# Local attention: three split products of the output projection accumulate in one 256-column PSUM range

**Profile.** How to read it: one execution, slowest core, us unless ns; L and a number is a source line. 1 busy time by engine, 2 the same in 40 slices (tenths; PEclk the granted TensorE clock), 3 DMA queues, 4 the chain that set the end, 5 groups by cost and what they waited for, 6 DMA issues and landing times. The chain is left out here.

```text
span 1696.6 us, 37158 instructions
## 1 busy us (share of the span) xinstructions
PE 1530.4 (90%) x13956; PEld 1399.4 (82%) x13956; DVE 1002.0 (59%) x1895; ACT 834.8 (49%) x1484; POOL 391.2 (23%) x430
## 2 busy tenths in 40 slices
PE   7999999999999999999999986999999968899750
PEld 6999999999899999999999975888888868767640
DVE  4555555555555465455555551789899963554437
ACT  5564654546546455454554631555555533521533
POOL 1111111011011111101101101444444420150657
PEclk9999999999999999999999986999999998755775
DMA  6101101110110110110010017222222114300447
GB/s 215 34 1 32 31 5 26 31 31 0 31 31 0 31 31 0 31 31 24 7 31 25 0 38 183 70 69 68 72 78 75 60 57 137 114 13 2 144 135 244
DMA packets 105309, 94.85 MB, mean 56 GB/s; under 512 B 17792, under 2 KB 103216, under 8 KB 105264
## 3 DMA queue, kind: packets, MB, share of 16 engines
q1 hardware_dynamic: 103728, 90.04, 18.1%
q0 software_dynamic: 1536, 4.20, 0.8%
HBM read 71.15 MB, written 23.07 MB: 56 GB/s over the span
## 5 line engine op out<-in xcount | busy, mean ns | idle before, releaser
L373 PE MATMUL a_ps_out<-a_wvo,a_mix_hi 128*128 128x512 f32 x1024 | 370.8, 397 | 0.9
L615 DVE TENSOR_TENSOR a_mix_lo<-a_ps_mix,a_mix_hi 128x512 fp32r<-128x512 f32 x256 | 175.3, 690 | 228.2 <-ACT a_mix_hi L494 227.2
L419 PE MATMUL a_ps_qk<-a_xT_hi,a_wqk_hi 128*128 128x256 f32 x1024 | 298.3, 291 | 2.5 <-POOL a_xT_lo L289 2.4
L419 PE MATMUL a_ps_qk<-a_xT_hi,a_wqk_lo 128*128 128x256 f32 x1024 | 290.1, 283 | 0.0
L419 PE MATMUL a_ps_qk<-a_xT_lo,a_wqk_hi 128*128 128x256 f32 x1024 | 289.7, 283 | 0.0
L375 PE MATMUL a_ps_out<-a_wvo,a_mix_lo 128*128 128x256 f32 x1024 | 288.4, 282 | 0.0
L466 ACT ACTIVATE carried<-a_ps_qk 128x512 f32<-128x512 f32 x256 | 152.8, 597 | 257.8 <-PE a_ps_qk L419 255.2
L494 ACT ACTIVATE a_mix_hi<-a_ps_mix 128x512 fp32r<-128x512 f32 x256 | 152.4, 595 | 189.1 <-PE a_ps_mix L359 189.1
L373 PEld LDWEIGHTS a_ps_out<-a_wvo,a_mix_hi 128*128 128x128 f32 x1024 | 193.4, 189 | 40.8 <-DVE a_y_and_res L627 3.6
L297 POOL TENSOR_TENSOR a_x_hl<-carried,a_x_hl 64x1024 fp32r<-64x1024 f32 x32 | 77.2, 2412 | 541.2 <-ACT a_x_hl L508 541.1
L419 PEld LDWEIGHTS a_ps_qk<-a_xT_hi,a_wqk_hi 128*128 128x128 f32 x1024 | 196.3, 192 | 5.0 <-issue 2.7
(11 more groups left out here) (263 smaller groups left out, 3254.8 us busy)
## 6 DMA issues: line engine op xcount, KB each, us to landing
carried<-x SPq DMA_DIRECT2D x32, 256.0 KB, 4.1
results<-l_zeros SPq DMA_DIRECT2D x16, 512.0 KB, 3.8
a_xT_raw<-xT SPq DMA_DIRECT2D x16, 256.0 KB, 3.6
a_y_and_res<-x SPq DMA_DIRECT2D x16, 256.0 KB, 2.7
x<-a_y_and_res SPq DMA_DIRECT2D x16, 256.0 KB, 2.2
l_x_nat<-x SPq DMA_DIRECT2D x16, 256.0 KB, 3.0
l_x_res<-x SPq DMA_DIRECT2D x16, 256.0 KB, 2.7
x<-l_y SPq DMA_DIRECT2D x16, 256.0 KB, 2.2
```

Source lines behind the costliest of these rows:

```text
L373: pe.matmul(ps_out[:, p, :, :], mix_hi[:, j % RING, hp, :], wvo[:, k, :, :], start=start, stop=False)
L419: last = pe.matmul(dst, w, v[:, c, :], start=(n == 0), stop=(n == 3 * KC - 1))
L615: dve.tensor_tensor(lo, src, hi, ALU.subtract).then_inc(mix_lo_done, 1)
```

**Timings so far.**

| what | value |
|---|---|
| three runs | 1700.36, 1703.14, 1698.76 us |
| profiled execution | 1698.33 us, its span 1696.6 us |
| TensorE matmuls busy, whole span | 1530.4 us (90%), 13956 instructions |
| VectorE busy | 1002.0 us (59%), 1895 instructions |
| ScalarE busy | 834.8 us (49%) |
| from 270 to 600 us: TensorE, VectorE, ScalarE busy | 324.47, 181.27, 175.27 of 330 us |
| granted TensorE clock from 70 to 900 us | 1.00 |

**Task.**

```python
# x: (64 batches, 64 tokens, 256), 16 heads of 128
q, k, v = x @ Wq, x @ Wk, x @ Wv              # per head
scores  = einsum('bhqd,bhkd->bhqk', q, k) * 128 ** -0.5 + mask
attn    = softmax(scores)
out     = einsum('bhqk,bhkd->bhqd', attn, v)  # heads side by side
x       = layernorm(x + out @ Wo)             # then the other two sublayers
```

**Modification.** Of each head pair's output products, the one of 512 columns (high mix by the high and the low matrix) becomes two of 256 columns, both with the same stationary `mix_hi`, and both accumulate into the left half of the bank, where the third product already goes. The right half stays unused. VectorE's second addition in `residual` goes, and the two semaphores of the additions become one.

```diff
             def load_xres(u):
 
                 if not (isinstance(u, int) and u == 0):
-                    sp.wait_ge(left_added, PAIRS * u)
+                    sp.wait_ge(x_added, PAIRS * u)
...
                 if half == 0 and j % (2 * KC) == 0 and not first:
-                    pe.wait_ge(right_added, PAIRS * (unit - 1) + p + 1)
+                    pe.wait_ge(x_added, PAIRS * (unit - 1) + p + 1)
                 for hp in range(HP):
...
-                    pe.matmul(ps_out[:, p, :, :], mix_hi[:, j % RING, hp, :], wvo[:, k, :, :],
-                              start=start, stop=False)
+                    pe.matmul(ps_out[:, p, 0, :], mix_hi[:, j % RING, hp, :], wvo[:, k, 0, :], start=start, stop=False)
+                    pe.matmul(ps_out[:, p, 0, :], mix_hi[:, j % RING, hp, :], wvo[:, k, 1, :], start=False, stop=False)
                     last = pe.matmul(ps_out[:, p, 0, :], mix_lo[:, j % RING, hp, :], wvo[:, k, 0, :],
                                      start=False, stop=stop)
...
             def residual(unit, p, first):
 
-                n = PAIRS * unit + p + 1
                 if p == 0:
...
-                dve.tensor_tensor(y[:, p, :], ps_out[:, p, 0, :], x_res[:, p, :], ALU.add).then_inc(left_added, 1)
-                dve.wait_ge(left_added, n)
-                dve.tensor_tensor(y[:, p, :], ps_out[:, p, 1, :], y[:, p, :], ALU.add).then_inc(right_added, 1)
+                dve.tensor_tensor(y[:, p, :], ps_out[:, p, 0, :], x_res[:, p, :], ALU.add).then_inc(x_added, 1)
 
             def moments(unit, p):
 
                 n = PAIRS * unit + p + 1
-                dve.wait_ge(right_added, n)
+                dve.wait_ge(x_added, n)
```

More of the change, by code:

```diff
@@ L155, in local_attention @@
         proj_done = sem("proj_done")
-        left_added = sem("left_added")
-        right_added = sem("right_added")
+        x_added = sem("x_added")
         stats_done = sem("stats_done")
```

**Effect.** About level: a run takes 0.38% less time than it did.

The changed kernel took 1693.76 us (median of seven runs, 1691.05 to 1696.1) against 1700.36 us before: ratio 0.9962, 95% interval 0.995 to 0.9974, so 4.4 to 8.5 us less. The profiled execution took 1696.1 us, the slowest of its seven; the one of before took 1698.33 us, less than any of the seven runs of before beside it (1698.38 to 1703.14 us). So the two spans (1694.4 and 1696.6 us) show less of the difference than the medians do, and what follows compares stretches.

A forecast was written before the change was run, and what follows sets the result against it. The prediction took TensorE to bound the kernel where the change acts, in local attention. A 3.6 us gain from waits against a 2.6 us loss from added matmuls left one microsecond, unresolved; with a possible slowdown: 1701 us, range 1695 to 1709.

The forecast's parts named there:

- The wait of TensorE: Before a new unit's first output, TensorE waits for the second addition's end: 3.6 us in 14 waits, which should go.
- the larger wait: TensorE's wait for the mix's low part, 11.8 us, comes before the residual in VectorE's order and stays.
- The cost of the third matmul: Local attention's output products: three matmuls take 0.3525 us against 0.350 a pair, about 2.6 us more over 1024 head pairs.
- The stronger slowdown: Triples advancing like query and key projections, 0.360 us each: 10.2 us more, near 1707 us; slower by over 0.3%: 0.25.
- almost none of VectorE's 13.6 us: VectorE loses 32 additions of 424 ns, 13.6 us in all, almost none of it on the path.

**Why the prediction was wrong.**

The prediction set a gain of 3.6 us against a loss of 2.6 us and forecast no measurable change, 1701 us within 1695 to 1709. The kernel came out at 1693.76 us, below that range and 6.6 us faster than before. Two terms of the sum failed: the loss, which the runs do not show, and the end of the sublayer, which the sum leaves out.

**The main cause of the gain is VectorE's second addition, not the products.** With that addition left out and the 512-column product kept, the kernel took 1692.91 us; with the three 256-column products and an addition of the same cost put back, it took 1701.71 us; before, it took 1700.68 us beside these runs.

**The wait of TensorE: right in place, and nearly in size.** The prediction said that TensorE waits for the end of the second addition before a new unit's first output product, 3.6 us in 14 waits, and that this goes. It went from the list of waits. A fifteenth wait, in the last unit, which the profile lists under "issue" with 0.3 us, went as well, and the 15 steps that held these waits became 4.0 us shorter in all. Moving the first token pair's two additions into VectorE's idle time, with everything else as before, gave 3.4 us (1697.3 against 1700.68 us, 1.9 to 4.9 by the interval). It was also right that the larger wait, 11.8 us for the mix's low part, stays: it measured 11.9 us.

**The cost of the third matmul: the term that was mis-sized, 2.6 us in the sum and nothing clear of scatter in the runs.** The prediction took 0.350 us for a pair of a 512- and a 256-column product from four pairs in one stretch and 0.1175 us for a 256-column matmul from four mixes, and multiplied a difference of 0.0025 us by 1024. This holds for most head pairs, but not for all: in the changed kernel four triples (three 256-column products each) took 1.37 us (400.96 to 402.33) in one group and 1.41 us (402.80 to 404.21) in the next. Over the 806 distances between the first products of neighbouring head pairs from 60 to 990 us the median is 353 ns with triples and 351 ns with pairs in the kernel without the second addition, close to the prediction's figures. But 159 of the triples took only 340 to 343 ns, which brings their mean to 350.8 ns, against 351.5 ns with pairs. Why these were faster no run shows. Whole steps say the same: where nothing but the products differs, the second step of a unit, both kernels took 30.35 us. Fourteen such steps took 424.8 us before and 424.9 us after, and 425.0 us with pairs and no second addition, so the growth is not the triples'. The stronger slowdown that the prediction allowed for, 0.360 us a triple as the projections advance, did not come either.

The times bound it less closely: with the second addition put back, the kernel with triples took between 0.7 us less and 2.4 us more than before, so a cost of a microsecond is not excluded. In the profiled executions the two kernels with triples reached the first scores at 44.64 us, the three with pairs at 43.65 to 44.17 us. One execution of each does not show whether that comes from the triples.

The Trainium skill, "TensorE: Matmul & The Clock Gate", section "Wait — 56ns, not 53.3ns?", puts a fixed cost of about 2.5 ns on each matmul at the high clock, an estimated 2.6 us for 1024 more. The steps of this stream do not show it in sum, and the measurement decides.

**The end of the sublayer: left out of the sum.** The prediction said that almost none of VectorE's 13.6 us (32 second additions of 424 ns) is on the path, and counted nothing but the wait. Two of the 32 second additions are on it whole, those of the last unit, because the next sublayer's first load waits for the store behind them and TensorE waits for that load. From the last product to the store's issue it was 5.59 us before and 4.30 after: 0.92 us are the two additions, and 0.36 us a gap of VectorE that goes with them, for a reason that no run shows. The three kernels with a second addition had 5.57 to 5.59 us, the two without it 4.30.

**The sum.** 4.0 us of waits and 1.3 us at the end are 5.3 us, inside the measured 4.4 to 8.5 us. Where the 1.3 us up to the median difference come from is not shown, nor the 2.5 us up to the 7.8 us that the kernel without the second addition gained. In the profiled execution the last step of local attention was 1.0 us shorter (28.63 against 29.63 us), but that is not the change's: the kernel without the second addition, just as fast, had 29.48 there, and the one with triples and the addition put back 29.70. In that step the granted clock fell to its lower level (1.2 GHz) while TensorE waited 5.0 us for VectorE's part of the softmax; its mean from 988 to 1010 us was 0.77 after, and 0.69 before and in the other three kernels. The next sublayer's first load was issued 5.05 us earlier than before (1021.00 and 1026.05), and in the last sublayer 2.4 us of the lead were gone again in that execution. From the second sublayer's last store to the end it took 302.8 us, against 300.4 before. The kernel with both additions and the first pair's moved took 302.7 there, so that this stretch was long does not come from the change alone. Whether the change shifts it at all stays open.

**What to carry to other kernels.**

When several accumulated products are read by one engine and added there, look at what waits for the last read: an accumulation that saves a read is worth the waits behind it, here 5.3 us by the traces, and not the 13.6 us of the reader's busy time. Look at the place where the loop ends too: work that hides in every turn of it stands in the open in the last. And a difference of a few nanoseconds a matmul, taken from a handful of neighbouring starts, should be read over whole steps before it is multiplied by a thousand.

**What the runs showed of the hardware.**

- In this fp32r stream, in which every matmul brings its own weight load, splitting 1024 matmuls of 512 columns into two of 256 columns each, with the same stationary operand loaded twice, cost nothing clear of scatter: fourteen steps that differ in nothing else took 424.8 us before and 424.9 us after, and 425.0 us in the unsplit kernel without the second addition. TensorE's weight-load time went up (1399.4 to 1452.2 us busy), its matmul time hardly (1530.4 to 1532.3 us).
- A 512-column matmul advanced the stream by 0.23 us and a 256-column one by 0.114 to 0.120 us, depending on the stretch, all at a granted clock of 1.00, the higher of the two levels (2.4 GHz). Three 256-column matmuls into one range took 353 ns in most head pairs and 340 to 343 ns in a fifth of them (159 of 806).
- At the end of the sublayer VectorE's gap ahead of the second token pair's aggregate was 0.51 us in the three kernels with a second addition and 0.15 us in the two without, while ahead of the first token pair's it was 0.15 us in all five. No run shows why.
